# A decoder layer on one core: mask loads, marks and searches moved ahead of the layer norm, the selector moved behind the gathers

### Which function is being tuned?

```python
x = x + layer_norm(attn(layernorm(x)))            # q, k, v each by a two-layer MLP; scores * causal mask, no softmax
# cross attention: the first 5 positions whose mask is set, per token
idxs   = where(mask_T != 0, arange(1500), 1500)
padded = -top_k(-idxs, 5)[0]                      # 5 row numbers per token
vg     = ctx_pad[batch, padded]                   # gather
q = layer_norm(layernorm(x)) @ Wq * 64**-0.5; k, v = split(vg @ Wkv)
x = x + (softmax(q . k over the 5 rows) . v) @ Wout
# experts: top 2 of 8, weights renormalised
x = x + sum_e weight_e * (silu(n @ w1[e]) * (n @ w3[e])) @ w2[e],   n = layernorm(x)
```

### What was edited?

On SyncE the first mask block is loaded ahead of x, and the others alternate with the weights. On ScalarE's queue the small `row` load goes first. VectorE marks block 0 ahead of the first layer norm, searches it inside that layer norm, and marks and searches blocks 1 and 2 and marks block 3 ahead of the self attention's values; block 3 is searched where block 2 was marked. GpSimd builds the selector `sel`, which the experts use, after the gathers and the first weight split.

```diff
         def _(sp):
+            sp.dma_start(mask_sb[:, 0, :], mask[0]).then_inc(mask_in[0], 16)
             sp.dma_start(x_tok[:, :, :], x.rearrange("(b p) c -> p b c", p=TB)).then_inc(x_in, 16)
-            sp.dma_start(mask_sb[:, 0, :], mask[0]).then_inc(mask_in[0], 16)
+            sp.dma_start(mask_sb[:, 1, :], mask[1]).then_inc(mask_in[1], 16)
             sp.dma_start(wa[:, :, :], w_attn).then_inc(wa_in, 16)
-            sp.dma_start(mask_sb[:, 1, :], mask[1]).then_inc(mask_in[1], 16)
+            sp.dma_start(mask_sb[:, 2, :], mask[2]).then_inc(mask_in[2], 16)
             sp.dma_start(wx[:, :, :, :], w_x).then_inc(wx_in, 16)
-            for b in range(2, NB):
-                sp.dma_start(mask_sb[:, b, :], mask[b]).then_inc(mask_in[b], 16)
+            sp.dma_start(mask_sb[:, 3, :], mask[3]).then_inc(mask_in[3], 16)
...
         def _(pool):
-            pool.wait_ge(cst_in, 16)
-            pool.tensor_tensor(sel[:, :, :], ident[0:2 * E, 0:E].unsqueeze(2).broadcast_to([2 * E, E, 128]),
-                               ident[0:2 * E, E:2 * E].unsqueeze(2).broadcast_to([2 * E, E, 128]),
-                               ALU.add).then_inc(sel_ready, 1)
             for j in range(NB * KS):
...
             split_low(0, 0, *WHOLE[0])
+            pool.wait_ge(cst_in, 16)
+            pool.tensor_tensor(sel[:, :, :], ident[0:2 * E, 0:E].unsqueeze(2).broadcast_to([2 * E, E, 128]),
+                               ident[0:2 * E, E:2 * E].unsqueeze(2).broadcast_to([2 * E, E, 128]),
+                               ALU.add).then_inc(sel_ready, 1)
...
         def _(act):
+            act.dma_start(row[:, :, :], rows.partition_broadcast(TB)).then_inc(row_in, 16)
             act.dma_start(cst[:, :], consts).then_inc(cst_in, 16)
             act.dma_start(col[:, :], cols).then_inc(col_in, 16)
-            act.dma_start(row[:, :, :], rows.partition_broadcast(TB)).then_inc(row_in, 16)
...
         def _(dve):
+            mark_rows(0)
             dve.wait_ge(x_in, 16)
             variance(x_tok, n=1)
+            dve.wait_ge(cst_in, 16)
+            index_rows(0)
             inverse(1)
             normalise(xn, x_tok)
-            dve.wait_ge(cst_in, 16)
-            mark_rows(0)
-            index_rows(0)
             mark_rows(1)
             index_rows(1)
+            mark_rows(2)
+            index_rows(2)
+            mark_rows(3)
             dve.wait_ge(row_in, 16)
             dve.wait_ge(qkv_ps, 3)
...
-            mark_rows(2)
+            index_rows(3)
...
             normalise(xn, x1)
-            index_rows(2)
-            mark_rows(3)
-            index_rows(3)
             dve.tensor_copy(top16[:, :, :], top[:, :, 0:KS]).then_inc(top16_ready, 1)
```

### What does the profiler show before the change?

The page is one execution under the profiler, slowest core; times in us unless marked ns, Lnnn a source line. Parts: engine busy times, 40 slices in busy tenths (PEclk is TensorE's granted clock), DMA queues, the critical chain, the costliest instruction groups (busy, mean ns, idle before and its releaser), DMA issues.

```text
span 159.3 us, 2126 instructions
## 1 busy us (share of the span) xinstructions
PE 139.8 (88%) x709; PEld 113.2 (71%) x709; DVE 119.9 (75%) x231; ACT 75.8 (48%) x141; POOL 111.4 (70%) x95
## 2 busy tenths in 40 slices
PE   7879968899959999299669899999999999949991
PEld 2336954554939999299559668989898989748970
DVE  0799993945368954914756979999999999994772
ACT  3447443363531587043326328866465655622710
POOL 4088876477885739910555539999999999995720
PEclk9969985799985799956965599999999999986999
DMA  4999426351105050550014140000000000000002
GB/s 146 312 345 312 103 57 232 55 201 44 41 18 202 0 198 0 198 202 0 0 34 164 25 173 4 2 0 2 0 0 4 0 0 0 0 0 2 0 0 58
DMA packets 4106, 12.47 MB, mean 78 GB/s; under 512 B 912, under 2 KB 2048, under 8 KB 3968
## 3 DMA queue, kind: packets, MB, share of 16 engines
q1 hardware_dynamic: 3040, 10.89, 21.0%
q0 software_dynamic: 640, 1.15, 2.9%
q10 hardware_dynamic: 416, 0.31, 0.7%
HBM read 12.11 MB, written 0.23 MB: 78 GB/s over the span
## 4 chain that ended last, share of the span: by engine, by line
POOL 34%; PE 29%; DVE 15%; issue 10%; ACT 5%; DMA 4%; DVEq 0%; ACTq 0%; POOLq 0%
POOL hw L427 13%; POOL wlo L397 12%; POOL cxT L385 6%; DVE xn L646 5%; PE bank L1042 3%; PE bank L1013 3%; PE bank L1043 3%; PE bank L1048 3%; PE bank L988 3%; PE bank L893 3%; DVE lidf L831 2%; DMA x_tok<-x 2%; DMA cxT<-ctx_rows,row_idx 2%; PE bank L1020 2%; PE bank L1002 2%
## 5 line engine op out<-in xcount | busy, mean ns | idle before, releaser
L427 POOL TENSOR_TENSOR hw<-gated,wb 128x448 f32<-128x448 f32 x32 | 41.0, 1296 | 6.9 <-ACT wb L565 4.1
L397 POOL TENSOR_TENSOR wlo<-raw,whi 128x192 fp32r<-128x192 f32 (+2 forms) x23 | 36.5, 1587 | 0.0
L857 DVE TENSOR_TENSOR hl<-hw,hh 128x448 fp32r<-128x448 f32 x32 | 31.6, 994 | 1.4 <-ACT hh L578 1.4
L385 POOL DMA_INDIRECT cxT<-ctx_rows,row_idx x20 | 23.0, 1149 | 8.6 <-issue 5.5
L1042 PE MATMUL bank<-xnh,whi 128*128 128x448 f32 (+2 forms) x68 | 26.7, 393 | 2.3 <-POOL wlo L397 2.2
L571 ACT ACTIVATE sil<-bank 128x448 f32<-128x448 f32 x32 | 17.5, 546 | 22.2 <-PE bank L1048 20.9
L1043 PE MATMUL bank<-xnh,wlo 128*128 128x448 f32 (+2 forms) x68 | 26.1, 384 | 0.0
L1048 PE MATMUL bank<-xnl,whi 128*128 128x448 f32 (+2 forms) x68 | 26.0, 385 | 0.0
L816 DVE TENSOR_TENSOR gated<-sil,bank 128x448 f32<-128x448 f32 x30 | 18.2, 609 | 3.6 <-ACT sil L571 3.2
L578 ACT CAST hh<-hw 128x448 fp32r<-128x448 f32 x32 | 17.9, 565 | 4.6 <-POOL hw L427 3.0
L1042 PEld LDWEIGHTS bank<-xnh,whi 128*128 128x128 f32 x68 | 14.4, 211 | 4.0 <-POOL wlo L397 2.6
(11 more groups left out here) (143 smaller groups left out, 241.5 us busy)
## 6 DMA issues: line engine op xcount, KB each, us to landing
raw<-w_ffn SPq DMA_DIRECT2D x8, 768.0 KB, 4.1
arena<-mask SPq DMA_DIRECT2D x4, 656.2 KB, 7.4
wx<-w_x SPq DMA_DIRECT2D x1, 1024.0 KB, 10.9
wa<-w_attn SPq DMA_DIRECT2D x1, 384.0 KB, 7.0
cxT<-ctx_rows,row_idx POOLq DMA_INDIRECT x20
x_tok<-x SPq DMA_DIRECT2D x1, 224.0 KB, 3.8
out<-x SPq DMA_DIRECT2D x2, 112.0 KB, 2.0
row<-rows ACTq DMA_DIRECT2D x1, 168.0 KB, 6.8
```

The costliest lines, as they stand in the source:

```text
L385: pool.indirect_dma_start(out=vt[:, b, k, :], out_offset=None, in_=ctx_rows, in_offset=bass.IndirectOffsetOnAxis(ap=row_idx[:, b, k:k + 1] ...
L397: pool.tensor_tensor(wlo[:, e % WS, a:z], raw[:, e % 2, a:z], whi[:, e % WS, a:z].bitcast(F32), ALU.subtract).then_inc(wlo_ready, 1)
L427: pool.tensor_tensor(hw[:, i % NS, :], gated[:, i % NS, :], wb[:, e % 2, :], ALU.mult).then_inc(hw_ready, 1)
L857: dve.tensor_tensor(hl[:, j % NH, :], hw[:, j % NS, :], hh[:, j % NH, :].bitcast(F32), ALU.subtract).then_inc(hl_ready, 1)
```

### How long did it take before?

| what | value |
|---|---|
| median of 3 runs | 167.32 us (161.07 to 169.19) |
| the profiled execution | 161.07 us; span 159.3 us |
| TensorE matmul, weight load | 139.8 us (88%), 113.2 us (71%) |
| VectorE, ScalarE, GpSimd | 119.9 us (75%), 75.8 us (48%), 111.4 us (70%) |
| mask loads | 4 x 656.2 KB, 7.4 us to landing (median) |
| load of x, of the rows, of the constants | 3.8, 6.8, 3.4 us to landing |
| mean granted TensorE clock | 0.882 of full speed |

### Did it help?

The edit cost 6.2% of the run time.

The changed kernel took 174.22 us (median of 12 runs, 168.13 to 179.30), the kernel before 161.46 us (12 runs, 158.52 to 169.19): the medians are 7.9% apart. The ratio of 1.0624 (95% interval 1.0518 to 1.073) compares the means of the fast runs alone, those within 1.5% of the fastest of their kernel: 168.13 to 170.64 us against 158.52 to 160.34 us. The profiled execution of the changed kernel took 178.14 us, with a span of 176.3 us against 159.3 us; a second profile of it, of a run of 169.82 us, stands among the experiments. TensorE, VectorE and GpSimd were busy for the same time within about 1 us (139.8, 120.7 and 110.2 us), so nothing costs more to compute: the 17 us by which the spans differ are waiting.

What follows compares the result with a forecast made beforehand. The attention path from x to the queries was to bound the scores: queries 2.3 to 4.2 us later, less 1.4 us of slack, so scores and the rest 1 to 3 us later. Forecast 169.2 us, range 164.0 to 173.5.

Steps and rivals of the forecast that it cites:

- within 2% as the likeliest case: Whole kernel: a time within 2% of before, chance 0.52, against 0.13 for faster and 0.35 for slower by over 2%.
- its delay of this path: From x through layer norm and self attention to the queries: these start 2.3 to 4.2 us later.
- the attention path pays: From x to the queries: about 4 us up to the first transposes; less 1.4 us slack, scores end 1 to 3 us later.
- x lands about 2 us later: Load of x behind a 656 KB mask, at 0.31 to 0.35 MB per us: about 2 us later.
- the forecast's 4 us: Delay up to the first transposes: later x, mark (1.71 us) and search (1.72 us, a third hidden), about 4 us.
- Three marks and two searches fill VectorE to about 20.6 us, roughly when the values come: VectorE ahead of the self attention's values: this mask work lasts until about when they come, 20.6 us.
- The last gather 4 us sooner: GpSimd's gathers: no 2.81 us bubble and a start about 2 us earlier, so the last begins 4 us sooner.
- 1.40 us of waiting for the last gather: TensorE before the last block's scores: its wait of 1.40 us was taken as all the attention path's slack.
- The work itself is unchanged, and the rest of the chain moves with the scores: Behind the scores: same work, shifted by the 1 to 3 us by which the scores end later.
- The forecast's other ending: If queries start as before: no 1.40 us wait, last 20 score matmuls 2.3 us less at higher clock, about 163.6 us.

### What the forecast had right and what wrong

The forecast was 169.2 us with a range of 164.0 to 173.5 us, 1% over the 167.32 us known then, and within 2% as the likeliest case. The medians measured are 174.22 us against 161.46 us, and 174.22 us lies 0.7 us above the range; by the ratio given with the result the changed kernel is 6.2% slower. The direction was right, and the size was not. That 169.2 us is close to the lowest times of the changed kernel (168.13 to 170.64 us) is luck: the forecast set out from 167.32 us, the median of three, and added 1.9 us, while the means behind the ratio are 159.61 and 169.57 us, 10.0 us apart. Two errors cancelled.

- Main cause, shown: the path from x through layer norm and self attention became 9.3 us longer (the second layer norm's statistics start at 31.87 instead of 22.58 us), and nothing behind it takes that up. With the last ten gathers replaced by plain loads in both kernels, so that TensorE's signals came on time, the changed one was 9.2 us late at this point, 10.2 us late where the scores end, and its profiled execution 10.6 us longer (spans of 163.9 and 153.3 us), about as much as the 10.0 us between the means of the two kernels as they stand. (The selector's place, which differs too, was not tried alone.) The step of the forecast that failed is its delay of this path: it said that the queries start 2.3 to 4.2 us later. The 8.65 us by which the values came later are 4.8 us of x, 1.4 us of mark and search, and some 2.4 us behind the last mask, as the next three points show.
- That the attention path pays, and that the gathers' gain is not worth what it costs, was right. "x lands about 2 us later" was 4.8 us: the mask ahead of it was there for VectorE at 6.79 us, and x at 9.35 us. The forecast took the mask's bytes at the full rate of before, but in the first 9 us of the changed kernel the DMA engines moved 132 and 261 GB/s in slices of 4.4 us, where before they had reached 312 GB/s in the second slice of 4 us. Nor was that rate the mask's and x's alone: up to 9.3 us it comes to 1.83 MB (197 GB/s), and the two are 0.90 MB of it; the rest belongs to the other loads.
- Mark and search around the first layer norm added 1.4 us more (tokens normalised from 12.72 instead of 6.57 us), less than the 2 us left for them in the forecast's 4 us. The terms it named, 2 us, 1.71 us and two thirds of 1.72 us, add up to 4.9 us; it did not say what overlaps.
- "Three marks and two searches fill VectorE to about 20.6 us, roughly when the values come" failed at the loads again. VectorE was through the second of these searches at 21.0 us, but the last mask let it go on only at 22.85 us, after a wait of 1.84 us, and the values, which needed nothing of it, stood behind it until 24.49 us, 8.65 us later than before. With block 3 marked behind the masked scores the values came at 21.71 us and the kernel took 168.27 us where the unaltered change took 173.78 us on the same chip; the lowest runs of the two, 166.92 and 169.82 us, are 2.9 us apart.
- "The last gather 4 us sooner" was right by the number, 39.31 instead of 42.94 us, and half of its reason was not: the gathers were to start about 2 us earlier, and the first started at 12.89 instead of 12.61 us, because it waited for the index of block 0, which came no sooner. The 3.6 us are the pause of 2.81 us and issues that took less time (the eleventh 0.94 instead of 2.17 us).
- What the forecast did not have is that an earlier gather brings nothing while TensorE's signals are late. In the changed kernel the fourth product of the head weights ended at 32.4 us by TensorE's row and was released to ScalarE at 42.82 us, so the queries started 19.9 us later (51.34 us by TensorE's timeline, 31.48 us before); in the second profile of the same kernel, of a run of 169.82 us, they started at 46.09 us, 14.6 us later. The profiled executions of the changed kernel lie 4.1 and 12.4 us (168.0 and 176.3 us) above the one without the last ten gathers (163.9 us).
- The kernel before pays too: with plain loads in the place of its last ten gathers its span fell from 159.3 to 153.3 us. These 6.0 us, where the forecast saw 1.40 us of waiting for the last gather, are that wait together with the kernel's own late signals. The changed kernel lost 4.1 and 12.4 us in the same way, so the earlier gathers won back at most 1.9 of the 6.0 us.
- How the loss divides in the kernel as it stands is not shown, because path and late signals overlap there. With the loads put back as before, and all else changed, the second layer norm's statistics started at 29.18 us, 2.7 us sooner than in the changed kernel, and the time was 172.96 us, hardly below the 173.78 us of the changed kernel on that chip: ScalarE's waits for late signals lasted until 40.66 us, just after the last gather's row (40.01 us).
- "The work itself is unchanged, and the rest of the chain moves with the scores" was right: 107.3 us from the scores to the end before, 108.4 us after. The forecast's other ending had the last 20 score matmuls at the higher clock, and so they ran: 2.46 us at a granted clock of 1.00 instead of 4.56 us at 0.50. It was no rescue, because the queries were so late.

Not settled: why signals come late. That GpSimd's gathers are needed for it is what the profiles show, one for each kernel: late signals vanished behind the tenth gather when SyncE issued the rest as plain DMAs of the same size, and between 28.5 and 38 us when the last ten were held back. What in a gather does it was not tried, nor why it shows mostly from about the twelfth gather on.

### What carries over to other kernels?

Before moving work ahead of the first load that everything waits for, look at which chain has the slack: here the gathers came 3.6 us sooner, and the chain from x, which had at most a wait of 1.40 us to give, became 9.3 us longer. Work that waits for a load should not stand in an engine's list ahead of work that is ready; one mask block in front of the values cost 2.4 us of the path (their matmuls ended at 22.05 us, and they were added at 24.49 us). And where an engine stands idle with a releaser that the profile can't name, compare the recorded end of the matmul with the start of its consumer before believing any sum of durations.

### What was not expected of the hardware?

- A matmul's signal came up to 10.4 us after the matmul's recorded end (32.4 and 42.82 us), always while GpSimd issued gathers or within about 2.6 us of the last one, and not once after the tenth gather when those were the last. The Trainium skill (Perfetto Trace Analysis, "DMA Instruction — SWDGE (GPSIMD)") says that a GpSimd DMA's recorded end is that of its descriptors and not of the data. The kernel before agrees: its last gather's row ends at 43.88 us and TensorE is released by the rows at 46.07 us.
- It is not the same from run to run: in two profiles of the changed kernel ScalarE lost 9.23 us in one wait, or about 3 us in each of three, and the spans were 176.3 and 168.0 us. With the last ten gathers replaced by plain loads the changed kernel's four runs lay within 1.1 us (165.69 to 166.77), against 5.6 us for the unaltered one in four runs (169.82 to 175.40). But the kernel before, with the same replacement, still ran from 155.05 to 165.35 us, so it is not shown that the gathers make the spread.
